# A four-layer sequence kernel on one core: scans of one state with operands in SBUF, and new places for the work of the recurrent layers

## The chip, the cores and the metric

The kernel runs on one core of a Trainium2 chip. A core has five engines that run their own instruction queues in order: PE (matrix products), DVE (vector work), ACT (activations), POOL (vector work too, on memory alone) and SP (which here only issues DMAs). They meet through semaphores. SBUF is the large on-chip memory, PSUM the small one that PE writes. The metric is device time in microseconds (us) of the whole program.

## The reference

Four layers run one after the other on 8 batches of 256 positions of width 512, all in float32: a recurrent layer (RWKV), a latent attention layer with an MLP, a second recurrent layer of the same form, and a small cross attention. The change touches the two recurrent layers alone. Cut to what matters, one of them computes:

```python
xa = ln(x)                                     # token shift, five mixes xk, xw, xv, xr, xg of xa and its neighbour
w = exp(-exp(time_decay + tanh(xw @ td_w1) @ td_w2))
r, k, v, g = xr @ Wr.T, xk @ Wk.T, xv @ Wv.T, silu(xg @ Wg.T)      # 32 heads of 16
def step(s, rkvw):                             # s: 16x16 per head, starts at s0
    a = k_t[..., :, None] * v_t[..., None, :]
    out = einsum('bhi,bhij->bhj', r_t, u * a + s)
    return a + w_t[..., :, None] * s, out
x1 = x + (group_norm(out) * g) @ Wo.T
xk2, xr2 = two mixes of ln(x1) and its neighbour
return x1 + sigmoid(xr2 @ Wfr.T) * (square(relu(xk2 @ Wfk.T)) @ Wfv.T)
```

## The kernel before, in words

The recurrence runs over time along the free axis: one row of a head's state is one scan `s[t] = w[t] * s[t-1] + k[t] * v[t]`. A batch has 16 groups (`NG`), g = 0 to 15, each a ring buffer of 128 partitions by 4 rows of 256 positions. For every group:

- SP loads a broadcast v into the ring buffer (8 buffers, so a load waits until the group 8 places before it is reduced);
- POOL (`drive`, three groups ahead) copies the initial state into the first column and multiplies the rest by k: 128x1020 elements;
- DVE (`wkv`) scans: two instructions of 512 elements, each two rows joined. The decay comes from `wrep`, a copy in PSUM that ACT makes (`next_decay`), of two rows side by side. Its first column holds 0, so that the joined row starts from the initial state in column 0;
- DVE or, for the groups in `R_ON_POOL`, POOL (`scale_by_r`) multiplies by r. DVE reads r from a PSUM copy that ACT makes (`next_r`);
- PE sums over the rows of a head (`reduce_heads`, two groups behind), and after four groups DVE reads the sum (`read_o`).

Around it stands the dense work, cut into jobs: `A_` and `F_` jobs make the inputs of the next batches (mixes, k, v, r, decay, gate), `C_` jobs do group norm and the output product of the batch before (`V_ROOT` is the inverse root of the group norm, 11 small DVE operations), `D_` jobs the second half of the layer (`D_XT` transposes and mixes, `D_FR`, `D_FK`, `D_FV` products) of the batch two before, `V_LN1`, `V_NORM2` and `V_LN2` layer norms. A pass t of the loop runs the 16 groups of batch t, and at each group the jobs that a table names for the engine: `PE_SLOTS`, `ACT_SLOTS`, `DVE_SLOTS`, `POOL_SLOTS`. The order on every engine is thus written by hand. Passes run from t = -2 to 9: t = 0 to 7 have scans, t = 8 and 9 only finish the last batches. The dense products share two PSUM buffers, so a job also waits until the one before it in its buffer is read (`free`).

What an engine does for a job is a branch of its `dense`; PE's products wait for the semaphores named there. In the diff, `st.n(b)` counts the batches done up to the one that is b behind.

Of the kernel before, what the change touches and what calls it, by code (L numbers as in the profile page):

```python
# [54 lines left out]
PE_SLOTS = [[A_XK, G_PG], [D_XT, A_PK], [C_OT], [D_FR], [A_XV], [D_FK], [A_XW, A_PV], [C_GNT], [D_FV], [A_XR, A_PD1],  # L55
            [C_WO], [A_PD2, A_PR], [A_XG], [F_XT], [A_CF], [F_W1]]
ACT_SLOTS = [[], [G_PG, D_XT], [A_PK, C_OT], [D_FR], [], [D_FK], [], [A_PV, C_GNT], [], [], [A_PD1], [V_NORM2, A_PD2],
             [A_PR, V_LN1], [], [F_XT], [F_W1]]
DVE_SLOTS = [[A_XK], [G_PG, D_XT], [V_ROOT], [C_OT], [A_XV], [], [A_XW], [C_GNT], [], [D_FV, A_XR],
             [C_WO, V_LN2], [V_LN1], [A_PR], [A_XG], [F_XT, A_CF], []]  # L60
POOL_SLOTS = [[A_XK], [], [], [], [A_XV], [], [A_XW], [], [], [A_XR], [V_LN2], [V_LN1], [], [A_XG], [], []]
# [34 lines left out]

class Step:
# [3 lines left out]
    def __init__(self, layer, t, u=None):  # L101
# [25 lines left out]

def pipeline(eng, layer, body):
# [10 lines left out]
def rwkv_layer(nc, layer, k, sems, w, x_src, x_dst, v_rows):
# [3 lines left out]
    with ExitStack() as ctx:  # L143
# [67 lines left out]
        with nc.Block() as block:  # L211

            @block.sync
            def _(sp):
# [74 lines left out]
            def _(pe):  # L289
                pe.wait_ge(s["zeros"], up_to(layer, 5, 5))  # L290

                def free(st, j):
# [118 lines left out]
                def body(st):  # L411
# [19 lines left out]
            def _(act):  # L431
# [1332 lines left out]
```

## Time and profile before

| | |
|---|---|
| median of three runs | 3397.67 us (3396.43 to 3397.84) |
| the profiled execution | 3401.43 us, its span 3399.7 us |
| mean granted clock of PE | 0.927 of full speed |
| busy: PE, DVE, POOL, ACT | 85%, 48%, 35%, 27% of the span |
| first recurrent layer, scans of t = 0 to 7 | 90.99 to 880.16 us |
| its end, t = 8 and 9 | 880.16 to 967.90 us |
| second recurrent layer, scans | 2247.74 to 3037.30 us |

Busy shares are means over stages with different limits: POOL is at rest in the attention layers, and PE nearly fills them. Shares of one stage are in the windows below.

### The profile page before, as it was taken

The page shows a single profiled execution, that of the slowest core. Times are in us where ns is not written, and L with a number is a line of the kernel's source. Part 1 is how long each engine was busy: PE and PEld are TensorE (multiplying, and loading weights), DVE is VectorE, ACT ScalarE, POOL GpSimd, SP SyncE. Part 2 cuts the span into 40 slices and gives each one's busy share as a digit, 9 for nine tenths or more (in the row PEclk, how much of TensorE's full clock was granted, in tenths as well). Part 3 has the DMA queues.
Part 4 walks back from the last instruction along what each step waited for, and adds up shares of the span by engine and source line. Part 5 has one row for each costly group of instructions (what it writes and reads, how often), then busy time and mean ns, then how long its engine had stood idle before and what let it go on. Part 6 is the DMA issues. An engine that isn't in the chain of part 4 may idle for free. (4 is left out here: it accounts for less than half of the span.)

```text
span 3399.7 us, 37707 instructions
## 1 busy us (share of the span) xinstructions
PE 2894.1 (85%) x13616; PEld 1808.0 (53%) x13616; DVE 1648.7 (48%) x2502; ACT 928.3 (27%) x1771; POOL 1191.4 (35%) x911
## 2 busy tenths in 40 slices
PE   5778888988569999999999998676889888866888
PEld 3445555554345665666666665354555554433554
DVE  1667767677414324333243332156776777771111
ACT  2213232232114424234242342122322232211111
POOL 2767676577200000000000000156776666740000
PEclk9889899998889999999999998787989899988999
DMA  4443333334050000000000000334333333422011
GB/s 153 115 106 101 104 98 102 94 96 108 32 191 9 8 20 7 15 15 7 21 7 15 8 1 7 132 90 115 102 96 95 104 100 99 105 63 72 34 56 49
DMA packets 92083, 233.85 MB, mean 69 GB/s; under 512 B 8176, under 2 KB 18928, under 8 KB 91392
## 3 DMA queue, kind: packets, MB, share of 16 engines
q1 hardware_dynamic: 91904, 231.46, 24.2%
q8 instruction: 112, 1.84, 0.2%
q14 instruction: 67, 0.55, 0.1%
HBM read 206.30 MB, written 25.14 MB: 68 GB/s over the span
## 5 line engine op out<-in xcount | busy, mean ns | idle before, releaser
L598 POOL TENSOR_TENSOR r_ring<-r_ring,r_kT 128x1020 f32<-128x1020 f32 x256 | 602.0, 2352 | 0.0
L775 DVE TENSOR_TENSOR_SCAN r_ring<-V,r_ring 128x512 f32<-128x512 f32 x512 | 594.1, 1205 | 4.7 <-issue 2.9
L612 POOL TENSOR_TENSOR r_ring<-r_ring,r_rT 128x1024 f32<-128x1024 f32 x128 | 301.7, 2357 | 226.4 <-DVE r_ring L775 226.2
L1270 POOL TENSOR_TENSOR l_xnew<-l_xtok,l_b 128x512 f32<-128x512 f32 x16 | 19.9, 1267 | 821.5 <-DMA x_after<-l_xnew 778.3
L407 PE MATMUL O<-r_ring,red 128*32 128x256 f32 x2048 | 180.4, 423 | 144.3 <-POOL r_ring L612 96.8
L1191 ACT ACTIVATE l_probs<-l_probs,l_small 128x512 f32<-128x512 f32 x256 | 182.5, 714 | 305.0 <-DVE l_small L1298 304.8
L1293 DVE CUSTOM_DVE_ANT_0 l_probs<-V,l_maskb 128x512 f32<-128x512 f32 x256 | 166.7, 689 | 190.7 <-PE V L969 188.7
L587 POOL TENSOR_TENSOR r_m<-r_m,r_ext 128x1024 f32<-128x1024 f32 x80 | 173.8, 2172 | 202.8 <-DVE r_m L755 202.8
L953 PE MATMUL D<-l_xnT,l_w 128*128 128x256 f32 x1024 | 239.2, 388 | 1.8 <-ACT l_xnT L1251 1.8
L1029 PE MATMUL D<-l_w,l_hidden 128*128 128x512 f32 x512 | 234.9, 604 | 0.0
L953 PEld LDWEIGHTS D<-l_xnT,l_w 128*128 128x128 f32 x1024 | 192.0, 192 | 68.9 <-issue 39.3
L328 PE MATMUL D<-r_th,r_w 64*128 64x256 f32 x768 | 127.7, 458 | 71.8 <-ACT r_th L492 38.7
L407 PEld LDWEIGHTS O<-r_ring,red 128*32 128x32 f32 x2048 | 46.2, 112 | 249.3 <-POOL r_ring L612 122.3
L780 DVE TENSOR_TENSOR r_ring<-r_ring,O 128x1024 f32<-128x1024 f32 x128 | 156.3, 1221 | 45.9 <-ACT O L541 42.5
L1029 PEld LDWEIGHTS D<-l_w,l_hidden 128*128 128x128 f32 x512 | 92.6, 189 | 137.7 <-issue 137.7
L969 PE MATMUL V<-l_kT,l_qT 32*128 32x512 f32 x512 | 146.0, 639 | 2.5 <-DVE l_small L1293 1.5
L980 PEld LDWEIGHTS D<-ident,l_probs 128*128 128x128 f32 x1024 | 118.9, 141 | 53.7 <-issue 41.9
L328 PEld LDWEIGHTS D<-r_th,r_w 64*128 64x128 f32 x768 | 76.1, 212 | 126.1 <-issue 46.1
L311 PE MATMUL D<-r_m,r_wk 128*128 128x256 f32 x512 | 120.7, 396 | 23.6 <-DVE r_gT L758 16.4
L980 PE MATMUL D<-ident,l_probs 128*128 128x128 f32 x1024 | 133.2, 273 | 7.1 <-ACT l_ring L1201 4.9
L311 PE MATMUL D<-r_m,r_wg 128*128 128x256 f32 x512 | 135.7, 431 | 0.0
L755 DVE TENSOR_TENSOR r_m<-D,r_sx 128x1024 f32<-128x1024 f32 x80 | 97.5, 1218 | 75.9 <-PE D L328 75.6
(184 smaller groups left out, 4585.8 us busy)
## 6 DMA issues: line engine op xcount, KB each, us to landing
r_ring<-v_rows SPq DMA_DIRECT2D x256, 512.0 KB
x_after<-r_xr SPq DMA_DIRECT2D x16, 512.0 KB, 9.6
l_w<-in_l_w SPq DMA_DIRECT2D x2, 4096.0 KB, 26.3
v_rows<-r_vb SPq DMA_DIRECT2D x256, 31.9 KB
r_xin<-in_x SPq DMA_DIRECT2D x8, 512.0 KB, 8.3
r_xr<-in_x SPq DMA_DIRECT2D x8, 512.0 KB, 8.3
l_xtok<-x_after SPq DMA_DIRECT2D x8, 512.0 KB, 3.7
l_ctok<-in_ctx SPq DMA_DIRECT2D x8, 512.0 KB, 3.6
```

The costliest lines, as they stand in the source:

```text
L311: m = pe.matmul(dst[:, o, :], wt[:, c, o * P:(o + 1) * P], x[:, c, :], start=(c == 0), stop=(c == NC - 1))
L328: m = pe.matmul(dst[:, 2 * half + i, :], w2[rows, f, i * P:(i + 1) * P], th[rows, f, :], start=True, stop=True)
L407: m = pe.matmul(O[32 * q:32 * q + 32, :], red[:, jg, :], ring[g % RING][:, q, :], start=(jg == 0), stop=(jg == 3))
L587: pool.tensor_tensor(m, m, ext[:, :, 1:T + 1], ALU.add).then_inc(s["mixed"], 1)
L598: pool.tensor_tensor(kv[:, :, 1:T], kv[:, :, 1:T], kT[parity][:, c:c + 1, 0:T - 1].broadcast_to([P, 4, T - 1]), ALU.mult).then_inc(s["kv"], 1)
L612: pool.tensor_tensor(ring[g % RING][:, :, :], ring[g % RING][:, :, :], rT[st.parity][:, g // 4:g // 4 + 1, :].broadcast_to([P, 4, T]), ALU ...
L775: dve.tensor_tensor_scan(half, wrep[c % 2][:, :], half, 0.0, ALU.mult, ALU.add)\
L953: m = pe.matmul(dst, wt[:, c, o * P:(o + 1) * P], x[:, c, :], start=(c == 0), stop=(c == NC - 1))
L980: m = pe.transpose(turned[:, kt, i, :], probs[tt][i][:, kt * P:(kt + 1) * P], ident[:, :])
L1029: x = pe.matmul(rows1[tt], hidden[:, c, tt * P:(tt + 1) * P], w2[:, c, :], start=(c == 0), stop=(c == NF - 1))
L1191: act.activation(p_[:, :], p_[:, :], ACT.Exp, bias=neg[:, 2 * tt + i:2 * tt + i + 1], scale=1.0 / DH, accum_out=total[:, tt * NH + h:tt * ...
L1293: dve.tensor_tensor_reduce(probs[tt][i][:, :], V[i][:, :], maskb[:, :], 1.0, MASKED, ALU.add, ALU.max, top[:, 2 * tt + i:2 * tt + i + 1])\
```

## The change

In all passes with scans:

- A scan instruction covers one row, 256 elements: four for a group, not two. Its decay operand is the batch's `decay` tensor in SBUF, its data the ring buffer in SBUF, and its initial value a column of `s0` in SBUF. The copies of the decay into PSUM (`next_decay`) are gone, and so are POOL's copies of the initial state into the ring buffer. Column 0 of the decay is 1 where it was 0. The copy of r in PSUM stays.
- `R_ON_POOL` has six groups, 3, 4, 8, 9, 13 and 15, where it had the eight odd ones.
- The tables of places are new.

At a layer's end pass t = 9 is gone. Pass 7 runs tables of its own (`*_LAST`), with new jobs `E_XT`, `E_FK`, `E_FR`: the work of `D_XT`, `D_FK`, `D_FR` for the batch one behind. Pass 8 puts its whole list (`*_END`) at one place: the `C_` jobs of the last batch, `D_FV` of the last but one, and the `E_` jobs of the last batch. An `E_` job makes the mix for `E_FK` first.

```diff
+LAST_JOBS = (G_PG, D_XT, C_OT, D_FR, C_GNT, C_WO, D_FK, D_FV, E_XT, E_FK, E_FR)
+END_JOBS = (C_OT, D_FV, C_GNT, C_WO, E_XT, E_FK, E_FR, E_FV)
...
-R_ON_POOL = (1, 3, 5, 7, 9, 11, 13, 15)
+DVE_SLOTS = [[A_XK], [G_PG, D_XT], [], [V_ROOT, C_OT], [A_XV], [], [A_XW], [], [C_GNT], [D_FV, A_XR],
+             [V_LN1, C_WO, V_LN2], [], [], [A_PR, A_XG], [F_XT], [A_CF]]
...
+PE_END = list(END_JOBS)
+DVE_END = [V_ROOT, C_OT, D_FV, C_GNT, C_WO, V_LN2, E_XT, E_FV]
+R_ON_POOL = (3, 4, 8, 9, 13, 15)
...
-    for t in (6, 7, 8, 9):
+    for t in (6, 7, 8):
         body(Step(layer, t))
...
                     elif j == D_FK:
-                        pe.wait_ge(s["mix2"], up_to(n, 10, 10))
+                        pe.wait_ge(s["mix2"], up_to(n, 10, 5 if early else 10))
...
-                def next_decay(batch_parity, n, c):
...
-                    act.activation(wrep[c % 2][:, :].rearrange("p (j t) -> p j t", t=T),
...
-                pool.memset(decay[0][:, :, 0:1], 0.0).then_inc(s["zeros"], 1)
+                pool.memset(decay[0][:, :, 0:1], 1.0).then_inc(s["zeros"], 1)
...
-                    pool.tensor_copy(kv[:, :, 0:1], s0[:, bass.ds(batch, 1), c, jg:S:4].rearrange("p a j -> p j a"))\
-                        .then_inc(s["s0_in"], 1)
...
-                    dve.wait_ge(s["wrep"], up_to(n, NC, c + 1))
-                    for i in (0, 2):
-                        half = ring[g % RING][:, i:i + 2, :].rearrange("p j t -> p (j t)")
-                        dve.tensor_tensor_scan(half, wrep[c % 2][:, :], half, 0.0, ALU.mult, ALU.add)\
-                           .then_inc(s["scanned"], 1)
+                    if g == 0:
+                        dve.wait_ge(s["decay"], up_to(n, 1, 1))
+                    for i in range(4):
+                        kv, j = ring[g % RING][:, i, :], g % 4 + 4 * i
+                        dve.tensor_tensor_scan(kv, decay[st.parity][:, c, 0:T], kv,
+                                               s0[:, bass.ds(st.t, 1), c, j:j + 1].rearrange("p a j -> p (a j)"),
+                                               ALU.mult, ALU.add).then_inc(s["scanned"], 1)
```

On DVE, one group in the loop (t = 2 to 5), before. L775 is the scan: the listing names it by its instruction form, with the buffers that it writes and reads (V is PSUM, r_ring SBUF, O the PSUM copy of r).

```order
L771 REGISTER_ALU
L772 REGISTER_ALU
L775 SCALAR_TENSOR_TENSOR r_ring<-V,r_ring 128x512 x2
L778 REGISTER_ALU
L780 TENSOR_TENSOR r_ring<-r_ring,O 128x1024
```

The same engine and place after the change. The scan is L809, r_decay and s (the initial states) are SBUF.

```order
L804 REGISTER_ALU
L809 ISA
L809 SCALAR_TENSOR_TENSOR r_ring<-r_decay,s,r_ring 128x256
L809 ISA
L809 SCALAR_TENSOR_TENSOR r_ring<-r_decay,s,r_ring 128x256
L809 ISA
L809 SCALAR_TENSOR_TENSOR r_ring<-r_decay,s,r_ring 128x256
L809 ISA
L809 SCALAR_TENSOR_TENSOR r_ring<-r_decay,s,r_ring 128x256
L815 TENSOR_TENSOR r_ring<-r_ring,O 128x1024
```

Two scans of 512 elements, one input in PSUM, became four of 256, both inputs in SBUF; an address is set before each.

On POOL, groups 11 to 13 of a pass in the loop, before: copy (L594), drive (L598), a mix (L587), multiply by r (L612).

```order
L612 TENSOR_TENSOR r_ring<-r_ring,r_rT 128x1024
L594 ISA
L594 COPY r_ring<-s 128x4
L598 TENSOR_TENSOR r_ring<-r_ring,r_kT 128x4x255
L593 ISA
L594 ISA
L594 COPY r_ring<-s 128x4
L598 TENSOR_TENSOR r_ring<-r_ring,r_kT 128x4x255
L585 REGISTER_ALU
L587 TENSOR_TENSOR r_m<-r_m,r_ext 128x1024
L611 REGISTER_ALU
L612 TENSOR_TENSOR r_ring<-r_ring,r_rT 128x1024
```

And after, groups 13 to 15 (L630 drives, L621 mixes, L644 multiplies by r).

```order
L630 TENSOR_TENSOR r_ring<-r_ring,r_kT 128x4x255
L619 REGISTER_ALU
L621 TENSOR_TENSOR r_m<-r_m,r_ext 128x1024
L643 REGISTER_ALU
L644 TENSOR_TENSOR r_ring<-r_ring,r_rT 128x1024
L630 TENSOR_TENSOR r_ring<-r_ring,r_kT 128x4x255 x2
L643 REGISTER_ALU
L644 TENSOR_TENSOR r_ring<-r_ring,r_rT 128x1024
```

The copies are gone, and drives follow each other with nothing between them.

On PE, the end of the first recurrent layer behind the last reduction (L407), before: transposes (L304), the centring of group norm (L352) and products (L319, L311).

```order
L407 MATMUL O<-r_ring,red 32x256 x28
L304 MATMUL D<-ident,r_c 128x128 x8
L352 MATMUL D<-centre,r_oP 128x128 x8
L319 MATMUL D<-r_wfr,r_e 128x512 x8
L311 MATMUL D<-r_e,r_wfk 128x256 x16
L304 MATMUL D<-ident,r_c 128x128 x8
L319 MATMUL D<-r_wfv,r_e 128x512 x8
L319 MATMUL D<-r_wo,r_c 128x512 x8
L304 MATMUL D<-ident,r_c 128x128 x8
L319 MATMUL D<-r_wfr,r_e 128x512 x8
L311 MATMUL D<-r_e,r_wfk 128x256 x16
L319 MATMUL D<-r_wfv,r_e 128x512 x8
```

And after (L453 the reduction, L398 the centring, L349 transposes, L364 and L356 products).

```order
L453 MATMUL O<-r_ring,red 32x256 x16
L398 MATMUL D<-centre,r_oP 128x128 x8
L364 MATMUL D<-r_wfv,r_e 128x512 x8
L349 MATMUL D<-ident,r_c 128x128 x8
L364 MATMUL D<-r_wo,r_c 128x512 x8
L349 MATMUL D<-ident,r_c 128x128 x8
L356 MATMUL D<-r_e,r_wfk 128x256 x16
L364 MATMUL D<-r_wfr,r_e 128x512 x8
L364 MATMUL D<-r_wfv,r_e 128x512 x8
```

One transposition and two products (wfr, wfk) have moved ahead of the last reduction, and the centring comes first.

## Rows read from the trace of the kernel before

**Rows 1.** Busy time of the engines by window: passes 0, 1, 2-6, 7, end; second layer's scans.

```profile
core 0: us, PE busy (x) PEld busy (x) DVE busy (x) ACT busy (x) POOL busy (x), PEclk, DMA share, GB/s
90.99:176.35 85.36, 63.76 (x335) 42.22 (x333) 60.47 (x61) 18.81 (x37) 68.36 (x49) 0.84 0.43 113
176.35:274.47 98.12, 72.11 (x386) 45.72 (x384) 69.66 (x82) 23.29 (x44) 70.95 (x53) 0.85 0.43 109
274.47:800.59 526.12, 459.73 (x2280) 284.56 (x2279) 373.54 (x458) 146.35 (x268) 351.24 (x259) 0.93 0.38 98
800.59:880.16 79.57, 54.03 (x279) 29.66 (x278) 64.95 (x79) 14.75 (x25) 56.61 (x42) 0.84 0.34 91
880.16:967.90 87.74, 59.98 (x183) 34.81 (x181) 20.68 (x45) 18.06 (x29) 1.29 (x4) 0.85 0.04 12
2247.74:3037.30 789.56, 647.03 (x3274) 400.11 (x3273) 568.67 (x676) 203.21 (x374) 547.61 (x402) 0.90 0.39 100
```

**Rows 2.** Groups of instructions in one pass (484.3 to 589.7 us): busy, mean, idle before.

```profile
L775 DVE TENSOR_TENSOR_SCAN r_ring<-V,r_ring 128x512 f32<-128x512 f32 x32 | 37.3, 1205 | 1.3 <-issue 1.1 <-DVE r_small L672 0.2
...
L708 DVE SCALAR_TENSOR_TENSOR r_e<-D,r_derived,r_e 128x255 f32<-128x255 f32 x8 | 3.3, 474 | 0.0
...
L735 DVE TENSOR_TENSOR r_xr<-r_xr,D 128x1024 f32<-128x1024 f32 x1 | 1.2, 1222 | 9.0 <-PE D L319 9.0
...
L598 POOL TENSOR_TENSOR r_ring<-r_ring,r_kT 128x1020 f32<-128x1020 f32 x17 | 40.0, 2352 | 0.0
L612 POOL TENSOR_TENSOR r_ring<-r_ring,r_rT 128x1024 f32<-128x1024 f32 x8 | 18.9, 2360 | 16.1 <-DVE r_ring L775 16.1
L587 POOL TENSOR_TENSOR r_m<-r_m,r_ext 128x1024 f32<-128x1024 f32 x5 | 10.9, 2172 | 9.1 <-DVE r_m L755 9.1
L594 POOL COPY r_ring<-s 128x4 f32 x16 | 3.1, 194 | 0.0
```

**Rows 3.** Line L704, a DVE addition of 4 columns, both inputs in SBUF: durations over the trace.

```profile
L704 DVE TENSOR_TENSOR r_e<-r_e,r_corner x32: 153/166/936, 295.0 to 3094.8; 128x4 f32<-128x4 f32 x32
```

**Rows 4.** Timeline of DVE and POOL around two of these (start, us, instruction).

```profile
811.99 0.81 DVE L704 TENSOR_TENSOR r_e<-r_e,r_corner 128x4 f32<-128x4 f32 x1 [3.10 <-ACT r_e L460]
...
814.28 0.93 DVE L704 TENSOR_TENSOR r_e<-r_e,r_corner 128x4 f32<-128x4 f32 x1
...
810.39 2.33 POOL L612 TENSOR_TENSOR r_ring<-r_ring,r_rT 128x1024 f32<-128x1024 f32 x1
...
812.82 2.33 POOL L598 TENSOR_TENSOR r_ring<-r_ring,r_kT 128x1020 f32<-128x1020 f32 x1
```

**Rows 5.** Timeline of DVE and POOL at four scans.

```profile
798.35 4.55 DVE L775 TENSOR_TENSOR_SCAN r_ring<-V,r_ring 128x512 f32<-128x512 f32 x4
...
798.43 2.35 POOL L598 TENSOR_TENSOR r_ring<-r_ring,r_kT 128x1020 f32<-128x1020 f32 x1
```

**Rows 6.** Timeline of PE, DVE and ACT behind the last scans of the first layer.

```profile
888.81 3.63 PE L352 MATMUL D<-centre,r_oP 128*128 128x128 f32 x16 [7.24 <-DVE r_e L708]
...
907.44 1.04 PE L304 MATMUL D<-ident,r_c 128*128 128x128 f32 x8
...
916.84 7.03 PE L319 MATMUL D<-r_wo,r_c 128*128 128x512 f32 x16
...
937.85 9.84 PE L319 MATMUL D<-r_wfr,r_e 128*128 128x512 f32 x16 [5.70 <-DVE r_e L704]
948.80 7.17 PE L311 MATMUL D<-r_e,r_wfk 128*128 128x256 f32 x32 [1.11 <-ACT r_e L464]
958.27 7.11 PE L319 MATMUL D<-r_wfv,r_e 128*128 128x512 f32 x16 [2.29 <-ACT r_e L468]
...
893.54 1.22 DVE L680 TENSOR_REDUCE r_small<-r_c 128x64 f32<-128x1024 f32 x1 [4.78 <-ACT r_c L472]
...
897.87 1.22 DVE L723 TENSOR_TENSOR r_c<-D,r_small 128x1024 f32<-128x1024 f32 x1
...
923.90 1.22 DVE L735 TENSOR_TENSOR r_xr<-r_xr,D 128x1024 f32<-128x1024 f32 x1 [4.38 <-PE D L319]
...
909.66 1.89 ACT L475 ACTIVATE D<-D,r_par 128x256 f32<-128x256 f32 x4
```

More of the change, by code:

```diff
@@ L46 @@
              A_PR: ("ruk", 1, 1), A_XG: ("shift_mixed", 5, 5), F_XT: ("mix0", 4, 4), A_CF: ("uv", 1, 1),
-             F_W1: ("tanh1", 8, 8)}
+             F_W1: ("tanh1", 8, 8), E_XT: ("mix2", 10, 10), E_FR: ("gate2", 1, 1), E_FK: ("relu", 1, 1),
+             E_FV: ("x_new", 1, 1)}
 TURN = {A_XK: 0, A_XV: 1, A_XW: 2, A_XR: 3, A_XG: 4}
@@ L53 @@
 (V_LN2, V_NORM2, V_LN1, V_ROOT, V_SCALE, V_READ_O) = range(100, 106)
[L55 to L61, printed above, removed]
-R_ON_POOL = (1, 3, 5, 7, 9, 11, 13, 15)
+PE_SLOTS = [[A_XK, G_PG], [D_XT, A_PK, C_OT], [], [D_FR], [A_XV], [D_FK], [A_XW], [A_PV, C_GNT], [],
+            [D_FV, A_XR, A_PD1, C_WO], [], [A_PD2], [A_PR, A_XG], [F_XT, A_CF], [], [F_W1]]
+ACT_SLOTS = [[], [G_PG, D_XT], [A_PK, C_OT], [D_FR], [], [D_FK], [], [A_PV, C_GNT], [], [], [A_PD1], [A_PD2],
+             [A_PR, V_NORM2], [V_LN1], [F_XT], [F_W1]]
+DVE_SLOTS = [[A_XK], [G_PG, D_XT], [], [V_ROOT, C_OT], [A_XV], [], [A_XW], [], [C_GNT], [D_FV, A_XR],
+             [V_LN1, C_WO, V_LN2], [], [], [A_PR, A_XG], [F_XT], [A_CF]]
+POOL_SLOTS = [[A_XK], [], [], [], [A_XV], [], [A_XW], [], [], [], [A_XR, V_LN2], [V_LN1], [], [A_XG], [], []]
+PE_LAST = [[G_PG], [D_XT], [C_OT], [], [D_FR], [C_GNT], [C_WO, D_FK], [], [], [D_FV], [E_XT], [], [E_FK], [E_FR],
+           [], []]
+ACT_LAST = [[], [G_PG, D_XT], [C_OT], [], [D_FR], [C_GNT], [], [], [D_FK, V_NORM2], [], [], [E_XT], [], [E_FK],
+            [E_FR], []]
+DVE_LAST = [[], [G_PG], [D_XT], [V_ROOT, C_OT], [], [], [C_GNT], [], [C_WO], [V_LN2], [D_FV], [], [E_XT], [], [], []]
+POOL_LAST = [[], [], [], [], [], [], [], [], [V_LN2], [], [], [], [], [], [], []]
+PE_END = list(END_JOBS)
+ACT_END = [C_OT, C_GNT, V_NORM2, E_XT, E_FK, E_FR]
+DVE_END = [V_ROOT, C_OT, D_FV, C_GNT, C_WO, V_LN2, E_XT, E_FV]
+POOL_END = [V_LN2]
+R_ON_POOL = (3, 4, 8, 9, 13, 15)
 LAG = 2
@@ L92, in in_step, with order, buffer, slots @@
 def in_step(t, j):
-    return 0 <= t - BEHIND[j] < B
+    if j in EARLY:
+        return t == B or t == B - 1 and j != E_FV
+    if j in KIND.values() and j != D_FV:
+        return 2 <= t < B
+    return 0 <= t - BEHIND[j] < B and not (j == D_FV and t > B)
+def order(t):
+    return {B - 1: LAST_JOBS, B: END_JOBS}.get(t, JOBS)
+def buffer(t, j):
+    return {B - 1: LAST_BUFFER, B: END_BUFFER}.get(t, BUFFER).get(j)
+def slots(st, g, table, last, end):
+    if st.first_t == B:
+        return end if g == LAG else []
+    return (last if st.first_t == B - 1 else table)[g]
 class Step:
@@ L107, in __init__ @@
         self.ahead, self.first = 0 <= t + 1 < B, 0 <= t + 2 < B
-        made = sum(in_step(i, j) for i in range(-2, t) for j in JOBS) + layer * B * NJ
+        made = sum(in_step(i, j) for i in range(-2, t) for j in (*JOBS, *EARLY)) + layer * B * NJ
         self.jobs = made if u is None else u * (2 * NJ) + made
@@ L618, in body @@
                         drive_ahead(st, g)
[L619 removed]
+                        for j in slots(st, g, POOL_SLOTS, POOL_LAST, POOL_END):
                             dense(st, j)
```

84 lines of the change are left out of this document (43 added, 41 removed).

## The prediction, made before the changed kernel had run

> **What bounds the kernel now.** I read the busy time by windows first, cut at the first scan of each pass. [rows 1] show a recurrent layer as 789 us of passes with scans (90.99 to 880.16 us, and 789.56 us in the second layer) and an end of 87.7 us. In passes 2 to 6, 526.1 us or 105.2 us each, PE is busy 91.9 us of a pass, DVE 74.7 and POOL 70.2. No engine is full: they wait for each other. The groups of one pass tell where. DVE stands 9.0 us before the sum of `C_WO`, waiting for PE's product; POOL stands 16.1 us before its multiplications by r, waiting for scans, and 9.1 us before its mixes [rows 2]. So PE's chain of products and DVE's queue of scans in fixed places pace a pass together, while POOL has 35 us to spare. DVE and POOL work side by side a good deal: in passes 0 to 7 POOL's busy time is 547.2 us and the scans take 16 x 2 x 8 = 256 instructions by 37.3 / 32 = 1.166 us, 298 us. That is 845 us in a stretch of 789, so at least 56 us overlap.
>
> **What a scan with two inputs in SBUF does beside POOL.** This decides the case, so it comes before the small terms. A scan now has one input in PSUM and one in SBUF. Four of them ran in 4.55 us from 798.35 us, the usual 1.14 us each, while POOL was inside a 2.35 us operation that began at 798.43 [rows 5]: no contention. DVE has small operations in the recurrent layers with both inputs in SBUF, and one of them falls beside POOL's work now and then: the addition of four columns on L704. It takes 0.153 to 0.166 us as a rule and 0.936 at worst [rows 3]. The long ones are beside POOL: started at 811.99 while POOL was in an operation of 810.39 to 812.72, it ended at 812.80; the other started at 814.28 while POOL was in one of 812.82 to 815.15, it ended at 815.21 [rows 4]. Both ended when POOL's operation ended, after 4 columns that need 0.16 us. So a DVE instruction that reads two SBUF tensors waits for the whole POOL operation. After the change all 512 scans of a layer (64 a pass) are of that kind.
>
> The Trainium skill, "SBUF — State Buffer", section "Who interferes with whom", says that a DVE instruction with two SBUF inputs contends with a GpSimd instruction that reads SBUF, that one input does not, and that the one that comes later blocks fully until the first is done. The trace agrees for DVE as the later one, by the 0.81 and 0.93 us above; that POOL waits for DVE in turn no row here shows. By that rule in full the sum below would be that of the rival with full exclusion, about 3830 us.
>
> **The change part by part.** The sums are made against the profiled execution, 3401.4 us (span 3399.7); it lies 3.8 us over the median of 3397.7, so the difference carries over.
>
> Scans. 512 elements take 1.205 us alone and 1.166 in a row [rows 2]; a second one adds 1.13 (2.33 us for two, from 37.3 / 16). With 0.14 us for start and end (L704's four columns take 0.16 in all), an element takes (1.205 - 0.14) / 512 = 2.08 ns, and four scans of 256 would be 4 x 0.53 + 3 x 0.06 + 0.14 = 2.45 us. The initial value is now a column in memory. The nearest row with such an operand is L708: 255 elements in 0.474 us, where an operation without it needs 1.222 us for 1,024 (L735), hence 0.16 + 255 x 1.04 ns = 0.42 [rows 2, 3]. So 0.054 more for each scan: 2.67 us a group. Ends: 39.2 and 42.7 us a pass; I take 42.7, since the operand is L708's kind. DVE also gets two multiplications by r that POOL had (1.22 us each).
>
> POOL. It loses 16 copies (3.1 us a pass) and two multiplications by r (2 x 2.36 = 4.7): 7.8 us. That work was covered, by POOL's waits of 16.1 and 9.1 us, so its loss gives nothing by itself; it counts below where POOL and the scans exclude each other. ACT loses four copies of the decay a pass; ACT is busy 146 of 526 us in passes 2 to 6 [rows 1], and DVE's wait before a scan is 1.3 us a pass in all [rows 2], the most that could come back.
>
> Passes with scans. If scans and POOL exclude each other, a pass needs at least their sum. POOL's time, 68.4, 71.0, 70.2 (351.2 / 5) and 56.6 us for passes 0, 1, 2 to 6, and 7 [rows 1], less 7.8, plus 42.7: 103.3, 105.9, 105.1 and 91.5. The passes now last 85.4, 98.1, 105.2 and 79.6. From this I take off 4 us a pass, since the start and the end of an operation need not hold anything (0.194 us for POOL's copy of four columns is nearly all start, and some 20 hand-overs). Then there is time in which neither runs, because POOL waits for a scan or a mix while DVE does other work or waits for PE. I followed one full pass down the tables. POOL reaches group 3's multiplication after three drives and waits through both mixes of `D_XT` (two times 1.65 us) and a multiplication by r: 4 to 5 us. In `V_ROOT` and the scaling (893.54 to 899.1 in [rows 6], 5.5 us) it has two operations of 2.36 to do: 1 to 3. Five mixes each wait for a DVE pass of 1.2 us: 5 to 6. At group 10 `V_LN2` on POOL waits for DVE's `C_WO`, whose product on PE (7 us) follows `D_FV`'s evacuation and `A_PD1`; the 9.0 us of today stand there, and POOL has two large operations and a mix, 6.9 us: 4 to 10. `F_XT`: 2. That is 16 to 29; I take 20, since POOL with a backlog fills some of it. The ends are 0 and 29. Passes 1 and 7 lack some of the dense work (15), pass 0 most (8). New lengths: 107.3, 116.9, 121.1, 102.5. Differences: +21.9, +18.8, 5 x +15.9 = +79.5, +22.9; **+143 us a layer**.
>
> The new places. They move DVE's waits behind more scans (`C_GNT` from group 7 to 8, `A_PR` from 12 to 13). What they were worth with scans as before no row tells: nothing at the least, at the most 105.2 - 91.9 = 13.3 us a pass, PE's spare time. With a pass set by DVE and POOL, PE's products are ready earlier than they are asked for, so I count nothing beyond the choice of 20.
>
> The end. Now 87.7 us from the last `read_o` [rows 1]. In the new list the last batch's chain begins at once: centring 3.63, square 1.0, root and scaling 5.5 (893.54 to 899.09), `D_FV` under it with up to 2 us left over, transposes 1.04, affine 1.89, gating 1.2, `C_WO` 7.03 [rows 6]: 23 us, where the sum of L735 now comes 43.7 us after the last read (923.90). Behind it 44.0 us remain now. PE's waits of 1.11 and 2.29 us between the three products [rows 6] go, as `E_FR` runs while ACT squares, and `E_FK` starts after one mix, 1.65 us sooner: 38.9. Together 62 against 87.7, -25.8. I take -24, since the first product after a pause took 9.84 us and not 7.1 [rows 6]; ends -18 and -27. `E_XT`, `E_FK` and `E_FR` of pass 7 add 1 + 7.2 + 7.1 us to PE, which has 25 us to spare there, and 3.3 us to DVE, in the 15 above. If that cover were gone, they would cost 3 to 15 us a layer. SP's last store is issued at the end as before.
>
> Sum: (143 - 24) x 2 = **+238 us**, 3401.4 + 238 = 3639, on the median 3636. I say 3640.
>
> **The rivals.** *The scans are not held up* (faster). Then POOL's relief costs nothing, a group's scans cost DVE 0.34 us more, which fits into its 30 us of idle time a pass, and the end gives 24 a layer; with 4 of the 13.3 us a pass from the places, five passes give 20: 2 x 44 = 88, 3313 us. Against it stands L704; for it, that L704 is an addition and not a scan. It decides if less than 3 us a pass of the overlap turns into waiting. *Full exclusion on both sides* (slower still): no 4 us off, and 29 not 20 where neither runs. Per layer 8 x 4 + 5 x 9 + 3 x 6 = 95 more: 3830. For it, that the L704s ended with POOL's operation to 0.1 us. The rule of the Trainium skill cited above, taken literally, is this rival. *One-sided*: a scan waits for the POOL operation in progress, but POOL starts its next one beside the scan. Each of some 20 hand-overs a pass then saves a scan of 0.66: 13 us a pass, 104 a layer: 3640 - 208 = 3432. No row shows POOL waiting for DVE, which speaks for it. *No change*: waiting eats exactly what the end gives (48 us, 3 us for each of 16 passes).
>
> **How the numbers follow.** The forecast and its surroundings (3540 to 3760) 0.62; full exclusion (3760 to 3860) 0.12; one-sided (3420 to 3540) 0.13; not held up 0.10; no change 0.03. The range of 3450 to 3800 leaves out the faster case, no change, and half of the top. A change of under 0.2% (7 us) is about what a measurement cannot tell from none. Faster 0.10, same 0.03, slower 0.87.
>
> **What the profile would show.** Scans of 256 elements with a median near 0.7 us and many of 1 to 3 us that end with a POOL operation; POOL's drives mostly at 2.35, some near 3 (if both sides wait). Passes 2 to 6 of 115 to 130 us, PE's busy time a pass unchanged; the end 60 to 66 us. Wrong would be: scans all under 0.8 us beside POOL, or passes of 105 us or less.

## The result, and the profile after

| | before | after |
|---|---|---|
| median | 3397.76 us (3396.43 to 3401.72) | 3789.62 us (3785.41 to 3794.13) |
| ratio | | 1.1151, 95% interval [1.1132, 1.1171] |
| span of the profiled execution | 3399.7 us | 3787.1 us |

The kernel is 11.5% slower, inside the range of the forecast (3450 to 3800), 150 us above the 3640 that it named and 10 us below the range's upper end. The windows after, cut at the same places as [rows 1] (first scan of passes 0, 1, 2, 7, last `read_o`, last operation of the first layer):

```profile
core 0: us, PE busy (x) PEld busy (x) DVE busy (x) ACT busy (x) POOL busy (x), PEclk, DMA share, GB/s
90.89:206.11 115.22, 70.16 (x335) 46.08 (x333) 111.31 (x96) 16.90 (x33) 72.33 (x32) 0.75 0.35 92
206.11:329.87 123.76, 75.04 (x385) 48.48 (x384) 116.93 (x117) 21.13 (x40) 74.00 (x36) 0.80 0.32 81
329.87:981.55 651.68, 485.05 (x2273) 303.40 (x2272) 602.30 (x627) 135.99 (x248) 366.62 (x172) 0.85 0.30 80
981.55:1102.94 121.39, 73.39 (x336) 43.19 (x336) 101.59 (x123) 20.23 (x33) 52.23 (x24) 0.79 0.21 53
1102.94:1165.30 62.36, 44.33 (x128) 24.77 (x128) 17.32 (x35) 11.29 (x18) 1.27 (x4) 0.84 0.06 17
```

A pass in the middle takes 651.68 / 5 = 130.3 us, where it took 105.2. DVE is busy 120.5 of them and idle in 9.9; before it was busy 74.7. The end is 62.4 us against 87.7. The groups of passes 2 to 6 (all five of them, so five times what [rows 2] has), first the scan and then POOL's three large operations:

```profile
L809 DVE TENSOR_TENSOR_SCAN r_ring<-r_decay,s,r_ring 128x256 f32<-128x256 f32 x320 | 401.2, 1313 | 6.6 <-issue 6.5
```

```profile
L630 POOL TENSOR_TENSOR r_ring<-r_ring,r_kT 128x1020 f32<-128x1020 f32 x80 | 209.4, 2632 | 0.0
L644 POOL TENSOR_TENSOR r_ring<-r_ring,r_rT 128x1024 f32<-128x1024 f32 x31 | 76.7, 2475 | 110.2 <-DVE r_ring L809 110.2
L621 POOL TENSOR_TENSOR r_m<-r_m,r_ext 128x1024 f32<-128x1024 f32 x25 | 63.7, 2548 | 118.1 <-DVE r_m L788 118.1
```

A scan takes 1.31 us in the mean; of the program's 1,024, counted one by one, 682 take 0.8 us or less (nearly all 0.7) and 342 take 1.1 to 2.8, mostly 2.6 or 2.8. Scans of the second kind are called held below. A drive takes 2.63 us in the mean where it took 2.35 [rows 2]: POOL waits too. The timeline shows a quiet stretch and a contended one; first DVE, then POOL (in brackets the engine's idle time before, and what ended it):

```profile
483.17 2.67 DVE L809 TENSOR_TENSOR_SCAN r_ring<-r_decay,s,r_ring 128x256 f32<-128x256 f32 x4
...
487.01 2.67 DVE L809 TENSOR_TENSOR_SCAN r_ring<-r_decay,s,r_ring 128x256 f32<-128x256 f32 x4
...
492.39 2.09 DVE L715 TENSOR_SCALAR r_small<-r_small 128x64 f32<-128x64 f32 x1
494.51 0.20 DVE L699 TENSOR_SCALAR r_small<-r_small 128x64 int32<-128x64 int32 x1
...
502.31 8.63 DVE L809 TENSOR_TENSOR_SCAN r_ring<-r_decay,s,r_ring 128x256 f32<-128x256 f32 x4
```

```profile
489.77 2.36 POOL L644 TENSOR_TENSOR r_ring<-r_ring,r_rT 128x1024 f32<-128x1024 f32 x1 [10.76 <-DVE r_ring L809]
492.09 2.34 POOL L630 TENSOR_TENSOR r_ring<-r_ring,r_kT 128x1020 f32<-128x1020 f32 x1
502.47 2.54 POOL L621 TENSOR_TENSOR r_m<-r_m,r_ext 128x1024 f32<-128x1024 f32 x1 [8.05 <-DVE r_m L788]
504.98 2.73 POOL L644 TENSOR_TENSOR r_ring<-r_ring,r_rT 128x1024 f32<-128x1024 f32 x1
507.68 5.41 POOL L630 TENSOR_TENSOR r_ring<-r_ring,r_kT 128x1020 f32<-128x1020 f32 x2
```

POOL waits 10.76 us until 489.77, and meanwhile four scans take 2.67 us. From 502.47 POOL works without a pause, and four scans take 8.63. They take turns with POOL's operations, one scan to one operation: two drives in a row take 5.41, 2.70 for each, of which a scan has some 0.66. So the POOL operation holds DVE off for about 2.04 us, and 0.3 of its 2.35 lie beside the scan.

### The profile page after: what moved, and what is told of

It is laid out like the page before. It is cut to its first block and busy times, and to the rows that moved or that the text cites. A ratio compares the mean times of both kernels' runs of the same rounds, so it can differ in the third digit from the quotient of the medians.

```text
span 3787.1 us, 38122 instructions
## 1 busy us (share of the span) xinstructions
PE 2971.1 (78%) x13616; PEld 1866.0 (49%) x13616; DVE 2369.6 (63%) x3046; ACT 895.7 (24%) x1707; POOL 1226.5 (32%) x623
## 3 DMA queue, kind: packets, MB, share of 16 engines
q1 hardware_dynamic: 91904, 231.46, 21.5%
## 5 line engine op out<-in xcount | busy, mean ns | idle before, releaser
L809 DVE TENSOR_TENSOR_SCAN r_ring<-r_decay,s,r_ring 128x256 f32<-128x256 f32 x1024 | 1272.5, 1303 | 9.0 <-issue 8.8
L630 POOL TENSOR_TENSOR r_ring<-r_ring,r_kT 128x1020 f32<-128x1020 f32 x256 | 671.1, 2637 | 34.2 <-DMA r_ring<-v_rows 34.0
L644 POOL TENSOR_TENSOR r_ring<-r_ring,r_rT 128x1024 f32<-128x1024 f32 x96 | 238.5, 2485 | 368.5 <-DVE r_ring L809 368.5
L453 PE MATMUL O<-r_ring,red 128*32 128x256 f32 x2048 | 175.4, 432 | 206.2 <-DVE r_oP L828 125.1
L621 POOL TENSOR_TENSOR r_m<-r_m,r_ext 128x1024 f32<-128x1024 f32 x80 | 200.0, 2500 | 401.3 <-DVE r_m L788 401.3
L356 PE MATMUL D<-r_m,r_wk 128*128 128x256 f32 x512 | 152.4, 470 | 71.6 <-DVE r_gT L791 64.5
L815 DVE TENSOR_TENSOR r_ring<-r_ring,O 128x1024 f32<-128x1024 f32 x160 | 195.3, 1221 | 14.6 <-ACT O L579 6.7
L453 PEld LDWEIGHTS O<-r_ring,red 128*32 128x32 f32 x2048 | 46.7, 114 | 311.6 <-issue 110.8
L373 PE MATMUL D<-r_th,r_w 64*128 64x256 f32 x768 | 140.7, 496 | 62.8 <-ACT r_th L539 39.0
L356 PEld LDWEIGHTS D<-r_m,r_wk 128*128 128x128 f32 x512 | 122.8, 244 | 100.4 <-DVE r_gT L791 68.6
L356 PE MATMUL D<-r_e,r_wfk 128*128 128x256 f32 x512 | 124.1, 404 | 40.1 <-DVE r_e L736 40.1
L356 PE MATMUL D<-r_m,r_wg 128*128 128x256 f32 x512 | 140.7, 443 | 6.8 <-DVE r_uv L800 6.8
```

The costliest lines, as they stand in the source:

```text
L356: m = pe.matmul(dst[:, o, :], wt[:, c, o * P:(o + 1) * P], x[:, c, :], start=(c == 0), stop=(c == NC - 1))
L373: m = pe.matmul(dst[:, 2 * half + i, :], w2[rows, f, i * P:(i + 1) * P], th[rows, f, :], start=True, stop=True)
L453: m = pe.matmul(O[32 * q:32 * q + 32, :], red[:, jg, :], ring[g % RING][:, q, :], start=(jg == 0), stop=(jg == 3))
L621: pool.tensor_tensor(m, m, ext[:, :, 1:T + 1], ALU.add).then_inc(s["mixed"], 1)
L630: pool.tensor_tensor(kv[:, :, 1:T], kv[:, :, 1:T], kT[parity][:, c:c + 1, 0:T - 1].broadcast_to([P, 4, T - 1]), ALU.mult).then_inc(s["kv"], 1)
L644: pool.tensor_tensor(ring[g % RING][:, :, :], ring[g % RING][:, :, :], rT[st.parity][:, g // 4:g // 4 + 1, :].broadcast_to([P, 4, T]), ALU ...
```

## The experiments

Times are medians; each ratio is to the kernel before, run between them on the same chip (medians 3401.92, 3399.52 and 3397.04 us in the three sets). A pass is one of passes 2 to 6 of the first layer.

**1. The new places alone.** The changed kernel, with the scans, the decay copies and POOL's copies of the initial state of before. The new end and the six groups of r stay in.

```diff
-                    for i in range(4):
-                        dve.tensor_tensor_scan(kv, decay[st.parity][:, c, 0:T], kv,
-                                               s0[:, bass.ds(st.t, 1), c, j:j + 1].rearrange("p a j -> p (a j)"),
-                                               ALU.mult, ALU.add).then_inc(s["scanned"], 1)
+                    for i in (0, 2):
...
+                        dve.tensor_tensor_scan(half, wrep[c % 2][:, :], half, 0.0, ALU.mult, ALU.add)\
...
```

> The changed kernel with the scans of the kernel before: two of 512 elements a group, decay copied into PSUM by ACT, initial state copied into the ring buffer by POOL; new places, new end and six groups of r on POOL kept. Theory (the scans' second SBUF input and POOL's reads exclude each other, and that is the whole loss): the scans take 1.2 us again whatever POOL does, the end is 60 to 64 us as in the changed kernel, passes 2 to 6 are 95 to 106 us, total 3250 to 3350 us, faster than before. Rival (the new places themselves cost, since DVE now waits behind other work): passes 2 to 6 stay above 115 us and the total above 3500 us.

3373.95 us, ratio 0.9919 [0.9903, 0.9936]: less gained than expected. All 512 scans take 1.2 us. The windows (passes 0 to 6, pass 7, end):

```profile
92.22:796.44 704.22, 592.81 (x2991) 377.28 (x2989) 537.74 (x613) 188.59 (x350) 458.16 (x347) 0.90 0.39 102
796.44:895.17 98.73, 74.58 (x336) 42.93 (x336) 73.66 (x91) 21.00 (x35) 52.03 (x40) 0.84 0.26 74
895.17:958.55 63.38, 45.32 (x128) 25.25 (x128) 17.33 (x35) 11.30 (x18) 1.28 (x4) 0.81 0.06 18
```

Passes 0 to 6 took 709.6 us before (90.99 to 800.59 in [rows 1]), so they give 5.4 us. The end gives 24.4 and pass 7 takes 19.2 of it back. What it waits for: PE runs `E_FK` in 9.44 us, where [rows 6] have 7.17 for that product, with the reduction queued behind it, and DVE stands 6.35 us before `read_o`. PE first, then DVE:

```profile
875.30 9.44 PE L359 MATMUL D<-r_e,r_wfk 128*128 128x256 f32 x32 [7.91 <-DVE r_e L754]
884.67 0.64 PE L456 MATMUL O<-r_ring,red 128*32 128x256 f32 x8
```

```profile
885.38 0.42 DVE L844 TENSOR_TENSOR r_oP<-O,r_uv 128x256 f32<-128x256 f32 x1 [6.35 <-PE O L456]
```

The new places have a price of their own on DVE: they put `V_ROOT` beside POOL's operations. Two of its small operations, 0.2 us each in the kernel before, take 1.33 and 2.40 us in every one of passes 2 to 6 (counted over the trace), some 3.3 us a pass. Each of them ends within 0.1 us of the end of a POOL operation. Whether a pass would be that much shorter without it, no run shows.

```profile
L717 DVE TENSOR_SCALAR r_small<-r_small 128x64 int32<-128x64 int32 x5 | 12.0, 2395 | 0.2
L733 DVE TENSOR_SCALAR r_small<-r_small 128x64 f32<-128x64 f32 x5 | 6.7, 1333 | 0.2
```

**2. The SBUF scans alone.** The kernel before with its places, its end and its groups of r, and only the scans changed (and what they make needless).

```diff
...
-                        dve.tensor_tensor_scan(half, wrep[c % 2][:, :], half, 0.0, ALU.mult, ALU.add)\
...
+                        dve.tensor_tensor_scan(kv, decay[st.parity][:, c, 0:T], kv,
+                                               s0[:, bass.ds(st.t, 1), c, j:j + 1].rearrange("p a j -> p (a j)"),
+                                               ALU.mult, ALU.add).then_inc(s["scanned"], 1)
...
```

> The kernel before with the scans of the change alone (four of 256 elements, decay and initial state from SBUF, no copies), places, end and eight groups of r on POOL as before. Theory: scans beside POOL take up to 2.8 us, passes 2 to 6 are 125 to 135 us, the end stays at 88 us, total 3780 to 3900 us. Rival (the places cost): 3400 to 3490 us, the upper end being 128 groups x 2 layers x 0.34 us of longer scans.

3890.89 us, ratio 1.1437 [1.1418, 1.1456], inside the expected range. A pass takes 135.7 us, and the scans' time is above that of the changed kernel:

```profile
L760 DVE TENSOR_TENSOR_SCAN r_ring<-r_decay,s,r_ring 128x256 f32<-128x256 f32 x321 | 441.1, 1435 | 1.2 <-DVE r_small L656 0.9
```

So the scans carry the loss by themselves, +489 us here (3890.89 against 3401.92), and +416 where places and end are new (3789.62 against 3373.95).

**3. Only the decay back in PSUM.** The changed kernel with its four scans and its column of initial states; ACT copies one row of the decay to PSUM for each four groups.

```diff
-                        dve.tensor_tensor_scan(kv, decay[st.parity][:, c, 0:T], kv,
+                        dve.tensor_tensor_scan(kv, wrep[c % 2][:, 0:T], kv,
...
```

> The changed kernel with one edit: ACT copies one row of the decay into PSUM for each four groups and the four scans read it there; initial state from SBUF. So the scans have one SBUF tensor and a column. Theory: no waiting for POOL, every scan 0.70 to 0.75 us, total within 40 us of e1_places and below the kernel before. Rival (four short scans with a column as initial value are what costs): above e1_places by 60 to 90 us or more. Second rival (the column in SBUF counts as a second input): scans of up to 2.8 us again, total near 3790 us.

3388.83 us, ratio 0.9968 [0.9956, 0.998]. One operand of one instruction is worth 400 us. No scan is held: all 1,024 take 0.72 to 0.75 us (counted over the trace). Passes 2 to 6 and their scans:

```profile
274.05:801.86 527.81, 452.72 (x2264) 289.02 (x2264) 428.39 (x628) 140.63 (x266) 317.65 (x171) 0.94 0.37 98
```

```profile
L824 DVE TENSOR_TENSOR_SCAN r_ring<-V,s,r_ring 128x256 f32<-128x256 f32 x321 | 214.1, 729 | 3.4 <-ACT V L582 2.9
```

A pass takes 105.6 us. Against this kernel, the changed one spends 37.4 us more of a pass inside scans ((401.2 - 214.1) / 5) and 9.8 more inside POOL's operations ((366.62 - 317.65) / 5), and its pass is 24.8 longer.

**4. POOL's drive writes and reads nothing.** The changed kernel with a memset of the same columns in place of the product with k.

```diff
-                    pool.tensor_tensor(kv[:, :, 1:T], kv[:, :, 1:T],
-                                       kT[parity][:, c:c + 1, 0:T - 1].broadcast_to([P, 4, T - 1]),
-                                       ALU.mult).then_inc(s["kv"], 1)
+                    pool.memset(kv[:, :, 1:T], 0.0).then_inc(s["kv"], 1)
...
```

> The changed kernel with POOL's drive (the multiplication of v by k) left out: a memset writes the same 1020 columns, so POOL reads nothing there; the recurrence then runs on zeros and the output is not the reference's. Multiplications by r and mixes on POOL stay as they are. If only POOL's reads exclude a scan: scans that run beside a memset take 0.72 us, those beside the other two up to 2.8; passes 2 to 6 fall to 105 to 112 us, total 3400 to 3480 us. If any POOL operation on SBUF excludes it: scans beside a memset are lengthened by up to the memset's own time (about 1 us), passes 112 to 118 us, total 3500 to 3600 us.

3472.85 us, ratio 1.0211 [1.0191, 1.0231], a pass 111.1 us: both inside the first answer, that only POOL's reads exclude a scan. The 168 scans that overlap a memset and no other POOL operation take 0.72 to 0.75 us (counted over the trace). An example, POOL and then DVE, two scans in 1.38 us:

```profile
91.32 0.95 POOL L630 MEMSET r_ring<- 128x1020 f32 x1 [3.33 <-DMA r_ring<-v_rows]
```

```profile
91.41 1.38 DVE L807 TENSOR_TENSOR_SCAN r_ring<-r_decay,s,r_ring 128x256 f32<-128x256 f32 x2
```

The 130 scans that are still held, for 1.2 to 2.8 us, lie beside mixes and multiplications by r. The Trainium skill, "SBUF — State Buffer", section "Who interferes with whom", says that a DVE instruction with two SBUF inputs contends with a GpSimd instruction that reads SBUF and not with one that only writes it. The trace agrees, by these 168. A shorter POOL operation (0.95 us, not 2.35) is a second difference of this run; the scans beside it, which are not lengthened at all, show that it is not the cause.

**5. Two long scans with the decay in SBUF.** The kernel of run 1, its doubled copy of the decay in SBUF.

```diff
-        wrep = k["V"]
+        wrep = [sb(f"wrep{i}", [P, 2 * T]) for i in range(2)]
```

> The kernel with the new places, end and groups of r alone (3373.95 us, two scans of 512 with the decay in PSUM), with one thing changed: the doubled copy of the decay that ACT makes lies in SBUF. POOL's copies of the initial state stay, the scans stay two of 512 elements. If the price of the change is that a scan with both inputs in SBUF and a POOL operation exclude each other, it is set by the scans' and POOL's time in sum, which is the same with two long scans as with four short ones: 3720 to 3820 us, contended scans of 3 us and more beside quiet ones of 1.2. If each scan instruction pays a hand-over to POOL of its own, half the instructions cost half: about 3580. If the four short scans or their column of initial states are to blame: 3365 to 3390, and all scans stay at 1.2 us.

3549.1 us, ratio 1.0438 [1.0421, 1.0456]: the theory that the price is the exclusive time in sum missed by 170 us, and the rival that counts scan instructions (3580) was near. Passes 2 to 6, the scan, and the drive:

```profile
296.70:872.62 575.92, 469.34 (x2272) 293.72 (x2264) 515.73 (x467) 147.44 (x268) 446.40 (x250) 0.89 0.35 90
```

```profile
L826 DVE TENSOR_TENSOR_SCAN r_ring<-r_wrep,r_ring 128x512 f32<-128x512 f32 x160 | 299.8, 1913 | 1.4 <-POOL r_ring L648 1.4
...
L648 POOL TENSOR_TENSOR r_ring<-r_ring,r_kT 128x1020 f32<-128x1020 f32 x80 | 215.0, 2687 | 0.0
```

The two engines wait for each other as long as in the changed kernel, but POOL pays more of it. Run 1 has 187.5 us of scans and 327.86 of POOL in its passes 2 to 6; a pass here has 22.5 us more inside scans ((299.8 - 187.5) / 5) and 23.7 more inside POOL's operations ((446.40 - 327.86) / 5), 46 together. The changed kernel has 37.4 and 9.8 against run 3, 47 together. A held scan lets the next POOL operation wait: with 32 scans a pass there are 14.6 held ones, with 64 there are 21. POOL is busy 89.3 of 115.2 us and has room; DVE has not.

**6. The old end.** The kernel of run 1 with passes 8 and 9 and without the `E_` jobs (the tables `*_LAST` and `*_END` are out of use).

```diff
-    return {B - 1: LAST_JOBS, B: END_JOBS}.get(t, JOBS)
+    return JOBS
...
-    for t in (6, 7, 8):
+    for t in (6, 7, 8, 9):
```

> The kernel with the new places, end and groups of r alone, with the old end again: pass 7 with no jobs of its own, passes 8 and 9 behind it, no E_ jobs. It leaves the places and the six groups of r. By the windows of the two traces, pass 7 should fall back from 98.7 to about 80 us and the end grow from 63 to about 88, so 10 to 12 us more in both layers together: 3383 to 3395. If pass 7 is long because of the new places and not because of the E_ jobs, it stays near 98 and the time rises by some 45, to 3420.

3390.42 us, ratio 0.9973 [0.9959, 0.9986], as expected. The profiled execution, 3401.78 us, is the longest of the nine, so its windows are rather long than short.

```profile
92.26:797.17 704.91, 589.52 (x2991) 375.10 (x2989) 537.60 (x612) 188.80 (x350) 458.48 (x347) 0.91 0.39 102
797.17:881.77 84.60, 57.27 (x283) 32.38 (x284) 69.33 (x81) 14.35 (x24) 52.08 (x40) 0.80 0.33 86
881.77:969.98 88.21, 60.44 (x183) 35.08 (x181) 20.70 (x45) 18.06 (x29) 1.29 (x4) 0.83 0.04 12
```

The layer takes 877.7 us against 876.9 before: the places alone give 4.7 us in passes 0 to 6 and lose 5.0 in pass 7. The new tables of pass 7 with their `E_` jobs cost it 14.1 us (98.73 - 84.60), and the new end saves 24.8 (88.21 - 63.38).

**7. `E_FK` and `E_FR` of pass 7 moved to the end.** The kernel of run 1, with both as `D_FR` and `D_FK` in the list of pass 8.

```diff
-LAST_JOBS = (G_PG, D_XT, C_OT, D_FR, C_GNT, C_WO, D_FK, D_FV, E_XT, E_FK, E_FR)
-END_JOBS = (C_OT, D_FV, C_GNT, C_WO, E_XT, E_FK, E_FR, E_FV)
+LAST_JOBS = (G_PG, D_XT, C_OT, D_FR, C_GNT, C_WO, D_FK, D_FV, E_XT)
+END_JOBS = (C_OT, D_FR, C_GNT, D_FK, C_WO, D_FV, E_XT, E_FK, E_FR, E_FV)
```

> The kernel with the new places, end and groups of r alone, with E_FK and E_FR (the two products of the last batch but one) taken out of pass 7 and put into the end list among the C_ jobs of the last batch, where PE waits for ACT and DVE. If pass 7 is long because E_FK runs cold and read_o stands behind it, pass 7 falls from 98.7 to 84 to 88 and the end grows by less, since 7 us a layer of its products lie in waits: 3350 to 3365. If the end's PE is the chain already, it grows by the 17 us of the two products and their waits, and the time stays at 3370 to 3385.

3371.26 us, ratio 0.9914 [0.9897, 0.993], not to be told from run 1 (0.9919 [0.9903, 0.9936]).

```profile
797.38:889.03 91.65, 56.71 (x288) 30.14 (x288) 74.79 (x91) 17.91 (x32) 52.12 (x40) 0.80 0.28 83
889.03:955.89 66.86, 56.54 (x176) 34.03 (x176) 17.32 (x35) 14.30 (x21) 1.29 (x4) 0.91 0.05 16
```

Pass 7 lost 7.1 us, not 11 to 15, and the end grew by 3.5, not 17. Both theories had their sizes wrong. The time lies at the lower end of the second one's range, by luck: the products cost the end little, as the first had it, but taking them out gave pass 7 back only half of the 14.1 us. What holds the other half no run shows. Runs 1 and 7 are the fastest of this case, 0.8 and 0.9% below the kernel before.

**8. One group in sixteen multiplied by r on POOL**, in the changed kernel.

```diff
-R_ON_POOL = (3, 4, 8, 9, 13, 15)
+R_ON_POOL = (8,)
```

> The changed kernel, with one group in sixteen multiplied by r on POOL instead of six: DVE does five more such products in each pass (1.2 us each, r from PSUM), POOL five fewer (2.36 us each). If scans and POOL's operations exclude each other, five POOL operations fewer shorten a pass by about 11.8 and five products on DVE lengthen it by 6.1: 5 to 7 us a pass, 3680 to 3710 us in all. If DVE alone is the bound and what it waits inside a scan does not depend on how many operations POOL has, the time rises by 6.1 a pass, to 3880; if the two cancel, 3790.

3818.52 us, ratio 1.1237 [1.1219, 1.1256]. It lies between the second answer (3880) and the third (3790), and far from the first. Five POOL operations fewer gave nothing back inside the scans: they take 402.3 us in passes 2 to 6, as in the changed kernel, and the pass is 134.1 us, 3.8 longer. Pass 7 is shorter (its scans end 8 us sooner, counted over the trace), so the whole grows by only 29 us.

```profile
332.10:1002.79 670.69, 480.51 (x2267) 300.65 (x2264) 627.18 (x653) 134.98 (x246) 310.24 (x148) 0.85 0.30 78
```

POOL is busy 62.0 us of a pass and DVE 125.4.

**9. Ten groups on POOL**, the other way.

```diff
-R_ON_POOL = (3, 4, 8, 9, 13, 15)
+R_ON_POOL = (1, 3, 4, 6, 8, 9, 11, 13, 14, 15)
```

> The changed kernel, with ten groups in sixteen multiplied by r on POOL (1, 3, 4, 6, 8, 9, 11, 13, 14, 15) instead of six: DVE loses four products a pass (1.22 us each), POOL gains four (2.36 us each). If the exclusive time of scans and POOL in sum sets the pass, it grows by 9.4 less what the products left open, some 4 to 9 us a pass: 3850 to 3930. If DVE is the bound and a POOL operation costs only as much as a scan then waits on DVE, the two answers of the run with one group speak for nearly no waits more (there five operations fewer left the time inside scans as it was): 4.9 us a pass less, 3700 to 3730; with 0.65 scans held for 2 us by each new operation it stays near 3790.

3817.25 us, ratio 1.1238 [1.122, 1.1257]. It fits neither answer well, and lies nearest the last one. Four products fewer on DVE (4.9 us a pass), but 5.1 more inside scans ((426.5 - 401.2) / 5), and single small operations of DVE are held too:

```profile
L809 DVE TENSOR_TENSOR_SCAN r_ring<-r_decay,s,r_ring 128x256 f32<-128x256 f32 x321 | 426.5, 1389 | 1.2 <-issue 1.0
...
L699 DVE TENSOR_SCALAR r_small<-r_small 128x64 int32<-128x64 int32 x5 | 11.3, 2258 | 0.2
```

```profile
333.63:992.96 659.33, 484.99 (x2264) 301.93 (x2264) 617.93 (x608) 133.65 (x244) 414.86 (x192) 0.86 0.30 80
```

By this run a product by r on POOL holds DVE up by about the 1.22 us that it takes on DVE; by run 8 it adds nothing inside the scans. The two do not agree on that price. Six groups are the best of the three, and one or ten cost less than 1% more.

**10. The drive in four pieces**, in the changed kernel.

```diff
-                    pool.tensor_tensor(kv[:, :, 1:T], kv[:, :, 1:T],
-                                       kT[parity][:, c:c + 1, 0:T - 1].broadcast_to([P, 4, T - 1]),
-                                       ALU.mult).then_inc(s["kv"], 1)
+                    for i in range(4):
+                        pool.tensor_tensor(kv[:, i, 1:T], kv[:, i, 1:T], kT[parity][:, c, 0:T - 1],
+                                           ALU.mult).then_inc(s["kv"], 1)
```

> The changed kernel, with POOL's drive of a group (1020 elements in one operation, 2.35 us) done as four operations of one row, 255 elements. The work is the same, POOL's time in sum is the same or somewhat more. If the exclusive time in sum sets the pass, nothing is won: 3790 to 3900. If DVE is the bound and pays at each scan the rest of the one POOL operation that got in ahead of it, a scan held by a row waits 0.3 to 0.5 us instead of 2.0, though more scans are held: of some 12 drives a pass that hold a scan now (25 us), half or more is given back, 6 to 18 us a pass: 3500 to 3700.

3668.85 us, ratio 1.0808 [1.079, 1.0826], as the theory that DVE pays expected, near the upper end of its 3500 to 3700: 121 us less than the changed kernel, for the same work. Passes 2 to 6, the scans and the drives:

```profile
312.00:928.26 616.26, 479.13 (x2272) 298.62 (x2264) 566.66 (x627) 135.70 (x248) 439.86 (x412) 0.87 0.32 85
```

```profile
L809 DVE TENSOR_TENSOR_SCAN r_ring<-r_decay,s,r_ring 128x256 f32<-128x256 f32 x320 | 354.9, 1168 | 7.9 <-issue 4.6 <-POOL r_ring L631 3.1
...
L631 POOL TENSOR_TENSOR r_ring<-r_ring,r_kT 128x255 f32<-128x255 f32 x320 | 285.2, 924 | 0.0
```

POOL is busy 88.0 us of a pass, 14.7 more than in the changed kernel, and the pass is 7.1 us shorter. DVE is busy 113.3, 7.1 less. More scans are held (some 37 a pass, where 21 were), most of them for only 0.4 us.

## Why the forecast was right in kind and short in size

The time lies in the forecast's range, but over the 3540 to 3760 given to the forecast and its surroundings (chance 0.62), in the interval of full exclusion (3760 to 3860, chance 0.12). The mechanism was right, and one term of the sum above all was too small; that the range still held was in part luck.

**What a scan with two SBUF inputs does beside POOL**: right. Runs 2 and 3 put the whole loss on that operand, and run 4 shows that it is POOL's reads: an operation that only writes holds no scan. The rival in which scans are not held up falls with the 342 long scans. The one-sided rival falls too: POOL's operations last 2.7 us in the contended stretch and 2.35 in the quiet one. Drives "mostly at 2.35, some near 3" was the wrong way round: their mean is 2.63.

**A group's four scans alone, 2.67 us**: right, 2.67 in the quiet stretch and 214.1 / 5 = 42.8 us a pass in run 3, forecast 42.7. **The hand-overs, 4 us a pass**: near; some 21 held scans a pass, 0.3 us each, make 6.

**The exclusive sum**, 105.1 less 4 = 101.1 us: counted over the trace, a scan or a POOL operation is under way in 98.8 us of a pass.

**"Time in which neither runs", 16 to 29, of which I took 20**: this step failed. It is 130.3 - 98.8 = 31.5 us, over the upper end. (The items listed for it add up to 16 to 26, not to 29; the sum was wrong, and the rival that used 29 took it over.) The ground that I gave, that "POOL with a backlog fills some of it", is refuted by POOL's waits: 22.0 us a pass before its multiplications by r and 23.6 before its mixes (110.2 / 5 and 118.1 / 5), where [rows 2] have 16.1 and 9.1. POOL has no backlog, it waits for DVE. The forecast added up two engines and followed POOL down the tables; but what fills the pass after the change is DVE alone. In the changed kernel and runs 5, 8, 9 and 10, POOL is busy 73.3, 89.3, 62.0, 83.0 and 88.0 us of a pass, and the pass of 130.3, 115.2, 134.1, 131.9 and 123.3 does not follow it. DVE's idle time is 9.9, 12.0, 8.7, 8.3 and 9.9. In the changed kernel 4.3 of it are waits for PE's product before the sum of `C_WO` and 2.5 waits for ACT before group norm's variance (21.5 and 12.5 us in passes 2 to 6):

```profile
L768 DVE TENSOR_TENSOR r_xr<-r_xr,D 128x1024 f32<-128x1024 f32 x5 | 6.1, 1220 | 21.5 <-PE D L364 21.5
L712 DVE TENSOR_REDUCE r_small<-r_c 128x64 f32<-128x1024 f32 x5 | 6.1, 1220 | 12.5 <-ACT r_c L519 12.5
```

A pass is DVE's busy time, its waits inside scans included, and some 10 us. By that account the sum is 44 us of other work, 43 of scans, and 37 of waiting inside scans, less 3.5 of overlap between neighbouring instructions. So the term to forecast was how often and for how long a scan is held. An upper bound for it, estimated afterwards: some 27 large POOL operations a pass, if each held one scan for 2.04 us, make 55 us, where 37 were measured.

**The new places, counted at nothing**: right with the scans of before, by run 6 (877.7 against 876.9 us a layer). Beside scans with two SBUF inputs it does not hold: a pass takes 135.7 us with the old places and eight groups of r on POOL (run 2) and 130.3 with the new ones and six, 5.4 less. The forecast sized its time in which neither runs without this term, and no run parts the places from the groups there. **The end, -24 us**: -25.4 (87.74 to 62.36). **The `E_` jobs of pass 7, counted as hidden**: wrong. Run 6 against run 1, both with the scans of before, gives 14.1 us a layer for the jobs and their tables, near the upper bound that I gave for the case without cover (3 to 15). PE had the time to spare, but in the wrong places: the product waits for DVE's mix, and the reduction that DVE needs waits behind the product.

Added up for a layer, measured less forecast: pass 0 +7.9, pass 1 +6.9, passes 2 to 6 651.7 - 605.5 = +46.2, pass 7 +18.9, end -1.3; +78.6, twice that is 157, and 3639 + 157 = 3796, against 3788.83 for the profiled execution. Some 9 of the 18.9 in pass 7 are what every pass has; the rest is put down to the `E_` jobs and their tables, which no run took out of the changed kernel. **The rival of full exclusion**, 3830, lay nearer than the forecast. Its 29 us where neither runs were the better number, but by luck, since they came from the wrong sum; its ground that the hand-overs save nothing was not the better one. The forecast that PE's busy time would not change was wrong as well: 97.0 us a pass against 91.9, at a mean granted clock of 0.85 of full speed in that window, where it was 0.93. Nothing shows that it set the time: DVE waits 4.3 us a pass for the product before the sum of `C_WO`, where [rows 2] have 9.0.

What stays open: why DVE's idle time is so nearly the same in these five kernels, what a product by r on POOL costs DVE (runs 8 and 9), and why such a product holds fewer scans than a drive or a mix: of the changed kernel's passes 2 to 6, 19 of 30 have a scan that ends just behind them and was held, against 66 of 80 drives and all 25 mixes.

## What to carry to other kernels

Before an operand of a DVE instruction moves from PSUM to SBUF, look at what POOL reads at that time: a copy into PSUM that ACT had time for was worth 400 us here. Where two engines exclude each other, don't add their times up; ask which of them is the bound, and what it waits for at each of its instructions. Fewer and longer instructions on the bound engine, or shorter ones on the other, move waiting to the engine that has room (runs 5 and 10). And a product moved under the scans of a last pass was not hidden here, since the reduction that DVE needs stood behind it in PE's queue (6.35 us, run 1).

## What was not expected of the hardware

- The turn of a short scan and a POOL operation is 2.70 us, not 0.66 + 2.35 = 3.01: about 0.3 us of the POOL operation excludes nothing.
- Instructions with one input can be held as well: the TENSOR_SCALAR of 128x64 on L715 took 2.09 us, begun 0.3 us after a drive and ended with it, while L699, of the same size, took 0.20 right behind it. In run 9, L699 took 2.26 us in the mean, and in run 1, where no scan is held, the same operation (L717 there) 2.40.
- Four pieces of 255 elements cost POOL more than one operation of 1,020: 285.2 us against 209.4 in five passes, waits included; the kernel was still faster.
